# The order of two VectorE operations in the attention steps of a four-layer kernel

### Which function is being tuned?

```python
scores = jnp.einsum('bqhd,bkhd->bhqk', q, k_all) * SCALE     # 512 cached + 32 new keys
scores = jnp.where(valid[:, None, None, :], scores, -1e+30)
probs = jax.nn.softmax(scores, axis=-1)
o = jnp.einsum('bhqk,bkhd->bqhd', probs, v_all)
o = o.reshape(bsz, seqlen, HQ * D)
return jnp.einsum('bse,de->bsd', o, Wo)
```

### Which lines change?

In each step VectorE's program has the maximum of head i + 2 ahead of the scaling of head i + 1, where it had them the other way round. No operation, buffer or wait is added or taken away.

```diff
         scale(0)
         keep_v(NU - 1)
         for i in range(STEPS):
+            if i + 2 < STEPS:
+                maxes(i + 2)
             if i + 1 < STEPS:
                 scale(i + 1)
-            if i + 2 < STEPS:
-                maxes(i + 2)
             if i >= HK and i % HK in (0, 2):
                 clear_rows(i)
```

### What did one profiled run look like?

The page is one execution under the profiler, slowest core; times in us unless marked ns, Lnnn a source line. Parts: engine busy times, 40 slices in busy tenths (PEclk is TensorE's granted clock), DMA queues, the critical chain, the costliest instruction groups (busy, mean ns, idle before and its releaser), DMA issues.

```text
span 376.7 us, 6196 instructions; the slowest of 8 cores (368.5 to 376.7 us)
## 1 busy us (share of the span) xinstructions
PE 363.4 (96%) x2078; PEld 240.5 (64%) x2078; DVE 192.7 (51%) x570; ACT 200.2 (53%) x563; POOL 157.0 (42%) x270
## 2 busy tenths in 40 slices
PE   8768999999999999999999999999999999999995
PEld 3448557444454445777777767777777777777773
DVE  6874663455455427765757666666757661001001
ACT  5141764587878835666657666666657771001000
POOL 7798664466754342772643707264450000000000
PEclk9989999999999999999999999999999999999999
DMA  6699929799996060426050330606059690000000
GB/s 132 195 237 227 319 62 282 216 275 340 315 313 248 1 224 2 124 101 224 0 192 34 89 136 2 224 3 207 18 180 341 245 352 2 0 0 28 0 0 28
DMA packets 21912, 55.72 MB, mean 148 GB/s; under 512 B 3225, under 2 KB 12250, under 8 KB 19322
## 3 DMA queue, kind: packets, MB, share of 16 engines
q1 hardware_dynamic: 15818, 35.85, 31.4%
q0 software_dynamic: 5600, 19.43, 15.1%
q10 hardware_dynamic: 464, 0.06, 0.1%
HBM read 54.73 MB, written 0.61 MB: 147 GB/s over the span
## 4 chain that ended last, share of the span: by engine, by line
PE 51%; DVE 19%; issue 16%; ACT 7%; another core or an unknown queue 3%; DMA 3%; POOL 1%; ACTq 0%; DVEq 0%; SPq 0%
PE bank L864 22%; PE bank L955 15%; DVE sm_t L1143 10%; ACT sm_t L1044 4%; PE bank L880 2%; DVE rden_t L1153 2%; DVE sm_t L1146 2%; PE bank L595 2%; PE bank L910 2%; PE bank L622 2%; PE bank L936 1%; DMA q<-kpad 1%; DVE nm_t L1148 1%; PE bank L919 1%
## 5 line engine op out<-in xcount | busy, mean ns | idle before, releaser
L864 PE MATMUL bank<-wqkv,keys 128*128 128x512 f32 x160 | 72.2, 594 | 0.0
L1044 ACT ACTIVATE sm_t<-sm_t,nm_t 128x544 f32<-128x544 f32 x64 | 48.0, 750 | 43.1 <-DVE nm_t L1148 43.0
L936 PE MATMUL bank<-pt_t,wqkv 128*128 128x128 f32 x512 | 68.3, 276 | 0.3
L797 POOL COPY keys<-wqkv 128x256 f32 x112 | 43.7, 438 | 58.8 <-issue 55.7
L910 PE MATMUL bank<-keys,q 128*128 128x512 f32 x128 | 66.2, 600 | 0.0
L936 PEld LDWEIGHTS bank<-pt_t,wqkv 128*128 128x128 f32 x512 | 62.2, 192 | 1.7 <-ACT pt_t L1061 1.4
L955 PE MATMUL bank<-wqkv,q 128*128 128x512 f32 x128 | 55.6, 595 | 0.0
L919 PEld LDWEIGHTS bank<-ident,sm_t 128*128 128x128 f32 x256 | 29.8, 141 | 39.8 <-DVE sm_t L1155 26.6
L1143 DVE CUSTOM_DVE_ANT_0 sm_t<-bank,rope,fmax_t 128x512 f32<-128x512 f32 x64 | 47.7, 746 | 6.2 <-remote 4.9
L955 PEld LDWEIGHTS bank<-wqkv,q 128*128 128x128 f32 x128 | 39.3, 309 | 15.6 <-ACT q L1083 0.7
L864 PEld LDWEIGHTS bank<-wqkv,keys 128*128 128x128 f32 x160 | 28.8, 190 | 29.1 <-issue 29.1
(11 more groups left out here) (158 smaller groups left out, 476.0 us busy)
## 6 DMA issues: line engine op xcount, KB each, us to landing
wqkv<-in_wqkv SPq DMA_DIRECT2D x12, 1024.0 KB, 14.8
wqkv<-in_k_pages SPq DMA_DIRECT2D x8, 1024.0 KB
wqkv<-in_wo SPq DMA_DIRECT2D x8, 1024.0 KB, 12.0
q<-kpad SPq DMA_DIRECT2D x4, 304.0 KB, 6.2
wqkv<-in_wb_t SPq DMA_DIRECT2D x1, 1024.0 KB, 8.7
wqkv<-kpad SPq DMA_DIRECT2D x3, 304.0 KB, 7.0
wqkv<-kpad SPq DMA_DIRECT2D x1, 576.0 KB, 9.3
keys<-in_xr SPq DMA_DIRECT2D x1, 512.0 KB, 5.8
```

The lines of the kernel that those rows point to most:

```text
L797: last = pool.tensor_copy(stage[:, b % K_RING, i:i + 1], cache[:, bass.ds(page, 1)])
L864: last = pe.matmul(pJ[u % len(pJ)].rearrange("p g d -> p (g d)"), x[:, c], weights[:, n % W_RING, c], start=(c == 0), stop=(c == LC - 1))
L936: last = pe.matmul(out_of(i), vg[:, b % 2, c, D * g:D * (g + 1)], pt[:, i % 2, P * c:P * (c + 1)], start=(c == 0), stop=False)
L1044: act.activation(sm_of(i), sm_of(i), ACT.Exp, bias=nm[:, i % 3:i % 3 + 1], scale=SCALE, accum_out=den[:, i % 4:i % 4 + 1]).then_inc(probs_ ...
```

### What were the times without the change?

| What | Value |
| --- | --- |
| Time, median of 3 runs | 377.93 us (377.15 to 377.93) |
| Profiled execution: its time, and its span on the slowest core | 378.75 us, 376.7 us |
| Spans of the 8 cores | 368.5 to 376.7 us |
| TensorE matmul busy | 363.4 us (96%) |
| VectorE busy | 192.7 us (51%) |
| ScalarE busy | 200.2 us (53%) |
| GpSimd busy | 157.0 us (42%) |
| Chain that ended last, share of the span | TensorE 51%, VectorE 19%, issue 16%, ScalarE 7% |

### What happened to the run time?

Run time went up by 1.6%.

| What | Before | After |
| --- | --- | --- |
| Time, median of 4 runs beside each other | 377.93 us (377.15 to 380.08) | 383.93 us (382.77 to 387.21) |
| Profiled execution: time, span | 378.75 us, 376.7 us | 382.77 us, 380.7 us |
| Cores 1 and 3: span | 373.9 and 376.7 us | 378.3 and 380.7 us |
| Cores 4 to 7: span | 368.5 to 371.7 us | 369.4 to 371.6 us |

The kernel became slower, by a ratio of 1.0164 with a 95% interval of 1.0088 to 1.0239.

What follows compares the result with a forecast made beforehand. TensorE and the VectorE-ScalarE loop were taken as nearly level; opening the loop leaves TensorE's pace. Of at most 6.5 us, a third of the rows' loss stays, some 4 us are won: 373.9 us, range 372.0 to 376.6 us.

Steps and rivals of the forecast that it cites:

- TensorE hangs on the loop of VectorE and ScalarE.: Attention steps: scale-maximum-exponential-sum loop nearly level with TensorE's work; first batch row took 20.74 us, a later one 21.80 us.
- Its scores need only be there, and they were finished a step before.: VectorE's early maximum: it can start during ScalarE's exponential, opening the loop, since its scores were finished a step before.
- The sum: Six later batch rows at about 1.0 us each, plus 0.63 us before the last turn: at most 6.5, some 4 won.
- The way to the other side: Scale behind a maximum awaiting fresh scores: turn waits some 0.3 us in two or three steps per row; near 382 us; slower 0.07.

Runs made afterwards that it cites:

- the last two experiments: Kernel before with value gathers started two steps later: 374.25 us; kernel after the change with new-key scores one step earlier: 379.43 us.
- the other four: Gathers left out: new order 376.55 us, old order 374.06 us; new order with one step of eight put back: 378.40 us; with gathers two steps later: 376.03 us.

### Why was the prediction wrong?

It forecast 373.9 us against 377.93 us before, and 383.93 us were measured: the sign was wrong.

**The main cause.** TensorE tells the other engines by semaphore updates what it has finished. In the batch rows (eight steps of attention each) but the last, these updates are held on some cores and then come in a burst, though the matmuls run on; that is called a hold here. It begins within the four indirect DMAs by which GpSimd gathers the next values and ends about a microsecond behind them: on core 3 after, the DMAs ran from 235.47 to 240.18, and no update came from 237.51 to 241.36, for 3.85 us. The maximum of a head needs such an update. With the maximum first, the scale of the next head, for which TensorE waits, stands behind the held maximum: the maximum started at 241.42, the scale ended at 242.97, the turn began at 243.03, 1.43 us later than TensorE could have begun. That is nearly all of the 1.5 us by which a row on core 3 then exceeds the 20.74 us that cores 4 to 7 take. Rows on core 3 went from between 21.5 and 21.8 us to 22.2 us, and core 3 sets the time. With the old order put back in that one step of eight alone, the kernel took 378.40 us, a ratio of 1.0004 to before; with the gathers of six of the eight batch rows left out, the new order took 376.55 us, a ratio of 0.9952.

**"TensorE hangs on the loop of VectorE and ScalarE."** The prediction took the loop of scale, maximum, exponential and sum for nearly as long as TensorE's own work. The wait was real but its cause was misread. On core 3 before, the eight steps of the loop in one row, from reciprocal to reciprocal, took 21.55 us, as long as the row. Seven of them took 2.46 to 2.64 us; one, with the held maximum in it, took 3.84 us:

```profile
237.78 0.16 DVE L1153 RECIPROCAL rden_t<-den_t 128x1 f32<-128x1 f32 x1 [0.91 <-ACT sm_t L1044]
241.62 0.16 DVE L1153 RECIPROCAL rden_t<-den_t 128x1 f32<-128x1 f32 x1 [0.33 <-ACT sm_t L1044]
244.08 0.16 DVE L1153 RECIPROCAL rden_t<-den_t 128x1 f32<-128x1 f32 x1 [0.91 <-ACT sm_t L1044]
```

With 2.46 us in its place the eight steps would take 20.17 us, by estimate from these rows, less than TensorE's 20.74 us. So the loop is the shorter one; it was late only behind a hold. The run with the gathers left out bears this out: the old order then ran every row on every core at 20.74 us and took 374.06 us. The trace of before told it: rows of cores 4 to 7 took 20.74 us, and on core 3 the maximum waited for "remote" (no instruction that the profile names) 4.9 us and ScalarE 10.9 us, which the prediction took to stay as they were.

**"Its scores need only be there, and they were finished a step before."** This is the step that failed. They were finished, but their update was not out. In the old order the maximum ran so late that the hold took only about 1 us from it, and the scale had run ahead of it. Taking the maximum early uses up that slack: its wait for held updates went from 4.9 to 22.5 us on core 3, in the same stretch of 171 to 300 us.

**The sum.** It added up at most 1.0 us in each of six rows and 0.63 us before the last turn to 6.5 us at most, and took some 4 us of it as won. By its own rows the bound is 7.0 us (six times 1.06, and 0.63), and two thirds of the rows' part with the 0.63 make 4.9 us; these slips are small beside the wrong sign. The loop itself was opened: ScalarE's wait for the negated maximum, 31.3 us before, is gone, and on core 3 the wait before the last turn fell from 0.63 to 0.21 us. Cores 0 and 2, where the update of the scores came through after 2.2 to 2.3 us, won 0.4 and 0.6 us a row and came to 20.74 and 20.8 us; on core 2 the hold was shorter than before, so that not all of this need be the order's. Cores 1 and 3 lost 0.6 to 0.7 us a row. Cores 4 to 7 had nothing to win and lost 0.6 us at the start and 0.43 us at the end of the attention steps, costs that the sum left out.

**The way to the other side.** The prediction had named it: a scale behind a maximum that waits for fresh scores, ending near 382 us. The time is close to what came, but it was placed in two or three steps of a row at 0.3 us, by mask and new-key work. It was one step at 1.4 us, by a held update.

### What carries over to other kernels?

In an engine's program that runs in order, what another engine waits for should not stand behind something that waits for a third engine, unless the third one's signal is known to be prompt; check the longest wait of that signal, not its mean. A wait that the profile puts down to "remote" while the work it waits for is long done is a finding by itself: look at it before the rows that name an engine. Where cores do the same work and some run at the pace of the busiest engine, the difference among cores, not the loop, is what is to be explained; here starting the gathers two steps later, in the old order, took the kernel to 374.25 us, a ratio of 0.9881 to before.

### What did the runs show of the hardware?

TensorE's semaphore updates can come microseconds after the end of the matmul that they belong to, while the matmuls behind it run on. On core 4 after, the update of the new-key scores came at 232.82, 0.05 us after the record of their last matmul ends (232.77). On core 3 it came at 241.36, 3.3 us after that end (238.07), and 3.3 us after it in all six rows with a hold of 3.8 us. The first six updates then came within 0.28 us; from 150 to 290 us all 214 updates of TensorE on core 3 came in the order of their matmuls.

Each hold goes with a gather: with the gathers left out it is gone (at most 1.03 us between two updates, against 3.85 us), with the gathers started two steps later it comes later too. It ends while that gather's data still moves: the fourth gather's record on core 3 ends at 240.18, TensorE's updates come from 241.36 on, 1.2 us later, the packets of the gathers' DMA queue go on to 244.09, and the gather's own updates come until 244.40, 4.2 us behind that record. With the gathers two steps later it was 1.1 us on one core (180.28 and 181.36, core 5; the gather's own updates until 185.56). On cores 0 and 2 after, two updates came through 0.5 to 0.6 us before the fourth gather's record ended, the next 1.4 us later. The plain loads of the output weights, at 211 to 380 GB/s by the page of after, pass without a hold on the same core: from 289 to 316 us no two updates of TensorE are more than 0.9 us apart.

The holds were on the cores of one die at a time: 0 to 3 in the runs before and after the change and in the last two experiments, 4 to 7 in the other four. On the other die no two updates of TensorE were more than 1.03 us apart in any of the eight profiled runs, from the second row's new-key scores to the last scores, with the same gathers. In the kernels with the gathers and the new-key scores where they were, the even cores of the die with the holds mostly had silences of 2.2 us and the odd ones of 3.7 to 4.2 us, but core 2 had 3.7 to 4.06 us before the change. Why one die, and what in the gather holds TensorE's updates, stays open.

One trace of it stands in all eight profiled runs: the cores with a hold lack records of the gathers' own updates, the others hardly any. On core 3 after, 418 of the 512 single updates were recorded, on core 4 all 512; over the runs with all gathers it is 360 to 435 on the cores with a hold and 508 to 512 on the others. Whether the recording itself has a part in the hold was not tried; every execution timed here has recorded spans of its cores, so none shows the kernel without it.
